# A graph network's first segment sums: every fourth group of one-hots made by ScalarE in place of VectorE

## The diff under test

In the stage `b_*` the fourth one-hots of every round of four groups, those in the last slot of `R`, are no longer made by VectorE with a comparison. ScalarE makes them as relu(1 - |seg - iota|): one Abs for each of the four tiles, two after its copy for the first group of the round and two after that for the second, and one Relu over all four after the copy for the third. The first two Abs wait until the slot's former sums are done. TensorE waits for the fourth groups on a semaphore of ScalarE. The last two of the 110 groups make no full round, and no group of ScalarE falls there.

```diff
+        s_dist0 = sem("s_dist0")
+        s_Ra0 = sem("s_Ra0")
...
-                since(dve, s_sum0, g - SLOTS + 1)
-                own = seg0[:, g * TG:(g + 1) * TG].unsqueeze(2).to_broadcast([P, TG, P])
-                nc.vector.tensor_tensor(R[:, g % SLOTS, :, :], iota[:, :].unsqueeze(1).to_broadcast([P, TG, P]), own,
-                                        ALU.is_equal).then_inc(s_R0, 1)
+                if g % SLOTS < SLOTS - 1:
+                    since(dve, s_sum0, g - SLOTS + 1)
+                    own = seg0[:, g * TG:(g + 1) * TG].unsqueeze(2).to_broadcast([P, TG, P])
+                    nc.vector.tensor_tensor(R[:, g % SLOTS, :, :], iota[:, :].unsqueeze(1).to_broadcast([P, TG, P]),
+                                            own, ALU.is_equal).then_inc(s_R0, 1)
...
                 nc.scalar.copy(vw0[:, g % 2, :, D0:D0 + H0], S0[:, g * TG:(g + 1) * TG, 2:W0P]).then_inc(s_wb, 1)
+                k = g // SLOTS
+                if k * SLOTS + SLOTS - 1 >= NG:
+                    continue
+                if g % SLOTS < 2:
+                    since(act, s_sum0, k * SLOTS)
+                    for j in range(2 * (g % SLOTS), 2 * (g % SLOTS) + 2):
+                        t = (k * SLOTS + SLOTS - 1) * TG + j
+                        done = nc.scalar.activation(R[:, SLOTS - 1, j, :], iota[:, :], ACT.Abs, scale=-1.0,
+                                                    bias=seg0[:, t:t + 1])
+                    done.then_inc(s_dist0, 1)
+                if g % SLOTS == 2:
+                    act.wait_ge(s_dist0, 2 * k + 2)
+                    nc.scalar.activation(R[:, SLOTS - 1, :, :], R[:, SLOTS - 1, :, :], ACT.Relu, scale=-1.0,
+                                         bias=ones[:, 0:1]).then_inc(s_Ra0, 1)
...
-                pe.wait_ge(s_R0, g + 1)
+                if g % SLOTS < SLOTS - 1:
+                    pe.wait_ge(s_R0, g // SLOTS * (SLOTS - 1) + g % SLOTS + 1)
+                else:
+                    pe.wait_ge(s_Ra0, g // SLOTS + 1)
```

## The program it belongs to

```python
h = jnp.maximum(_layernorm(x, axis=-1), 0.0)
q, k, v = (h @ W + b for each of Wq, Wk, Wv)          # (3125, 8, 8)
logits = jnp.sum(q[dst] * k[src], axis=-1) * scale + edge_attr_8
ex = jnp.exp(logits - seg_max[dst])
attn = ex / (segment_sum(ex, dst)[dst] + 1e-16)
out = segment_sum(v[src] * attn[..., None], dst)
x = x + out @ Wo + bo
# then a two-layer graph transformer on the same edges, with 4 heads of width 32
```

## Where the time went without the edit

| | |
|---|---|
| time, median of 3 runs | 2661.87 us (2659.18 to 2666.11) |
| profiled execution, its own time and span | 2666.8 us, 2665.0 us |
| share of the span: PE, DVE, ACT, POOL | 72%, 64%, 42%, 65% |
| stage `b_*`, first to last matmul start | 1253.5 to 1373.0 us, 110 groups |
| L1233 PE matmuls x880 in the stage | 115.3 us busy |
| L1206 DVE one-hots x110 | 75.3 us busy, 684 ns each |
| L1210 DVE products x110 | 46.7 us busy, 424 ns each; 5.1 us of waiting for L1233 |
| L1158 DVE shifts x4 (one ahead of the stage) | 6.9 us busy |
| L1223 ACT copies x110 | 23.9 us busy, 218 ns each; 91.3 us of waiting for L1233 |

### Its profile

The page is one execution under the profiler, slowest core; times in us unless marked ns, Lnnn a source line. Parts: engine busy times, 40 slices in busy tenths (PEclk is TensorE's granted clock), DMA queues, the critical chain, the costliest instruction groups (busy, mean ns, idle before and its releaser), DMA issues.

```text
span 2665.0 us, 36798 instructions
## 1 busy us (share of the span) xinstructions
PE 1930.6 (72%) x10325; PEld 1583.9 (59%) x10325; DVE 1705.2 (64%) x5696; ACT 1106.4 (42%) x2943; POOL 1735.5 (65%) x1769
## 2 busy tenths in 40 slices
PE   6888888842465666652977777777776777877777
PEld 2555555532343444432974777777774777777777
DVE  8777778763589986668974454545446445454545
ACT  6444444420155555540224444444444444444442
POOL 3677777777777777760002777777772777777773
PEclk8555555565588878775988777777777677777775
DMA  2000000013222233230003444444443444444443
GB/s 89 4 5 5 5 5 5 5 29 100 75 80 76 80 76 80 76 51 0 2 1 110 131 127 131 127 132 126 130 124 78 127 130 128 129 129 129 128 123 50
DMA packets 113978, 209.05 MB, mean 78 GB/s; under 512 B 46090, under 2 KB 57164, under 8 KB 113404
## 3 DMA queue, kind: packets, MB, share of 16 engines
q0 software_dynamic: 69504, 146.09, 20.4%
q1 hardware_dynamic: 44284, 60.61, 7.4%
HBM read 192.98 MB, written 13.60 MB: 78 GB/s over the span
## 4 chain that ended last, share of the span: by engine, by line
POOL 46%; PE 18%; issue 17%; DVE 16%; DMA 2%; ACT 1%; DVEq 0%; POOLq 0%
POOL arena L1368 18%; POOL kv L1368 13%; POOL kv L965 12%; PE PS L638 5%; PE PS L1233 4%; PE PS L615 2%; DVE arena L463 2%; POOL sorted_d L698 2%; DVE arena L548 2%; DVE arena L542 2%; PE PS L635 1%; DVE arena L458 1%; DVE work L772 1%; DMA arena<-kv_d,S 1%; PE PS L588 1%
## 5 line engine op out<-in xcount | busy, mean ns | idle before, releaser
L1368 POOL DMA_INDIRECT arena<-kv_d,S x526 | 512.4, 974 | 160.2 <-issue 159.6
L1368 POOL DMA_INDIRECT kv<-kv_d,S x352 | 343.5, 976 | 318.4 <-DMA kv_d<-arena 211.8
L1471 PE MATMUL PS<-work,R 128*128 128x128 f32 x1760 | 511.7, 387 | 35.8 <-DVE work L1403 35.7
L698 POOL DMA_INDIRECT sorted_d<-S,rows x416 | 415.4, 998 | 168.1 <-issue 143.5
L1462 PE MATMUL PS<-arena,work 128*128 x1760 | 358.2, 367 | 228.3 <-DVE work L1387 215.4
L965 POOL DMA_INDIRECT kv<-kv_d,S x439 | 428.6, 976 | 137.4 <-issue 126.1
L1462 PEld LDWEIGHTS PS<-arena,work 128*128 128x128 f32 x1760 | 308.8, 264 | 242.4 <-issue 241.8
L1471 PEld LDWEIGHTS PS<-work,R 128*128 128x128 f32 x1760 | 364.7, 256 | 55.1 <-issue 54.8
L1473 PEld LDWEIGHTS PS<-wts,R 128*128 128x128 f32 x1760 | 359.2, 253 | 0.0
L794 PE MATMUL PS<-kv,work 128*128 128x440 f16 x832 | 219.7, 422 | 151.1 <-DVE work L772 150.2
L1444 ACT ACTIVATE wts<-red 128x16 f32<-128x16 f32 x220 | 47.5, 216 | 632.3 <-DVE red L1395 632.3
(11 more groups left out here) (280 smaller groups left out, 3026.2 us busy)
## 6 DMA issues: line engine op xcount, KB each, us to landing
work<-segT_d SPq DMA_DIRECT2D x165, 256.0 KB, 3.3
kv<-kv_d,S POOLq DMA_INDIRECT x791, 2.7
arena<-kv_d,S POOLq DMA_INDIRECT x526, 2.8
sorted_d<-S,rows POOLq DMA_INDIRECT x416, 2.1
kv_d<-arena SPq DMA_DIRECT2D x12, 512.0 KB, 2.9
sorted_d<-S SPq DMA_DIRECT2D x1, 2200.0 KB, 8.0
S<-sorted_d SPq DMA_DIRECT2D x1, 2040.0 KB, 8.6
work<-in_edge_attr_dram SPq DMA_DIRECT2D x1, 1660.0 KB
```

Of the source, the lines that this page charges most:

```text
L698: gp.indirect_dma_start(out=sorted_d, out_offset=bass.IndirectOffsetOnAxis(ap=rows0[0:n, c:c + 1], axis=0), in_=S0[0:n, c, :], in_offset=N ...
L1368: gp.indirect_dma_start(out=ring[s][:, j, :], out_offset=None, in_=kv1_d[l], in_offset=bass.IndirectOffsetOnAxis(ap=S1[:, t, 1:2], axis=0) ...
L1471: nc.tensor.matmul(PS[:, ds(blocks[g % 3][j] * DM, DM)], R[:, s, j, :], vw[:, n % 3, j, :], start=False, stop=True, skip_group_check=True)
```

## Measured

The edit hardly moved the run time (+0.21%).

The changed kernel is a little slower: 2669.73 us as the median of 15 runs, against 2664.53 us for the kernel before in as many runs, a ratio of 1.0021 (95% interval 1.0013 to 1.0029).

A forecast was written before the change was run, and what follows sets the result against it. TensorE was taken to pace the first layer's sums at 1.00 us a group. A loss of 0.2 us in each of 27 rounds, about 5.5 us, on the kernel before gave 2667 us, between 2656 and 2677 us.

The forecast's parts named there:

- TensorE and not VectorE paces the stage: First layer's sums: TensorE takes 1.00 us a group; the opposite case, VectorE's pace, gives some 9 us less, 2653 us.
- the second copy of a round comes late by two Abs: ScalarE, group 4k+1: copy ends 0.82 us after its releasing sum; TensorE could start at 0.8 us, gets it at 1.0 us.
- this costs 0.2 us in each of 27 rounds: First layer's sums: TensorE's lateness costs 0.2 us, at most 0.4 us, a round; about 5.5 us, up to 10 us.
- The price of the Abs: ScalarE in the first layer's sums: each Abs taken as 0.3 us in a row of four.
- the second pair of Abs and the Relu cost nothing: ScalarE, later in each round: second pair and the 0.72 us Relu end before TensorE wants the fourth one-hot.
- the stage's delay goes on to the end: After the first layer's sums: the delay passes on unchanged, as all later gathers wait for the stage.

## Afterwards

### Why the prediction came out right

The main cause: on ScalarE two Abs stood ahead of the copy of the weights for the second group of each round, a copy whose lateness TensorE bears for only some 0.4 us. The copy started 0.60 us after the sum that releases it, TensorE got the group 0.2 us late, and a round of four groups took 4.19 us in place of 3.98 us. Over 27 rounds that would be 5.7 us; the medians of the two kernels differ by 5.2 us (2669.73 and 2664.53 us). With the Abs moved behind the copy, and nothing else changed, a round took 4.00 us and the kernel 2664.97 us (ratio to the kernel before 1.0011, 1.0001 to 1.0020); with one more Abs ahead of the copy it took 4.46 us and the kernel 2678.72 us.

The forecast was 2667 us, about 5.5 us above a kernel before of 2661.87 us, the median of 3 runs. The kernel after is 5.2 us above a kernel before of 2664.53 us, the median of 15. So the 2.7 us between forecast and result lie in the starting time and not in the effect. The steps of the forecast, one by one:

- That TensorE and not VectorE paces the stage. It was read from ScalarE's copies, which wait for nothing but a sum: they started in the same hundredth as VectorE's products, so both waited for the sum; in the whole stage 95 of the 110 pairs start within 0.02 us of each other. This held. After the change VectorE's 18.4 us less of one-hots stood against 18.4 us more of waiting, a part of it in a stage that had itself become longer. With this relief alone, without any work on ScalarE, the products waited 19.6 us in place of 5.7 us, and the kernel took 2664.99 us (ratio 1.0005, 0.9996 to 1.0014). VectorE was busy for over 90% of the stage before, and yet it was not the limit: TensorE's sums ended its waits.
- That the second copy of a round comes late by two Abs. It was forecast to end 0.82 us after its release, and TensorE to get the group at 1.0 us; the trace has 0.80 us and 1.03 us. With ScalarE's part alone, its results thrown away, the loss stayed whole (2671.66 us, a round of 4.18 us), so TensorE's lateness does not come from waiting for the one-hots that ScalarE delivers; that it is the place in the queue shows in the copy that starts on time once the Abs stand behind it.
- That this costs 0.2 us in each of 27 rounds. In sum this came out, but by luck, as two errors nearly cancel: the weight loads have the gap in 22 rounds and not in 27, and it is 0.26 us long there, 5.8 us in all.
- The price of the Abs came from the same operation in the later layers: 0.3 us each in a row. This held: 0.60 us for two, 0.89 us for three. The Trainium skill's page "ScalarE: Activation LUTs" (What ACT_TABLE_LOAD costs) has about 280 ns + 0.833 ns for each element of a row for an operation whose bias is a pointer, and an overlap of about 93 ns between operations in a row. By the page that is an estimate of 387 ns for one Abs over 128 elements and 0.59 us for two ahead of the copy; the trace agrees, with 386 ns before, 393 ns after and 0.60 us.
- That the second pair of Abs and the Relu cost nothing. The Relu was done at 1350.88 us in the round shown, and TensorE's sum of the third group, ahead of the fourth, was out at 1351.89 us. The second pair did delay the third copy, which started 0.32 us behind its product (median), but all 22 gaps stand ahead of second groups and none ahead of a third or fourth. This held.
- That the stage's delay goes on to the end. In the profiles the stage took 3.31 us longer and began 0.62 us earlier, and the span grew by 2.7 us: nothing behind it gave the delay back. The same shows between two other kernels: with the relief of VectorE alone the sums were done at 1370.3 us, with three Abs ahead of the copy at 1382.8 us, and the rest of the span was 1294.0 and 1293.8 us.
- What the forecast left out is the granted clock of TensorE behind the shifts' pauses and at the stage's start, which alone moved the profiled stage by some 2 us (0.75 us in the first round, 1.29 us behind the first shift), so that the two profiles differ by 3.31 us in the stage, less than the 5.7 us of the rounds. It lies inside the range that was given and does not come from the change as far as the runs show: the rounds behind a shift that ran at the low clock were those behind the first and second in the kernel before, behind the second after the change, and behind the third where ScalarE's added work ran with its results thrown away.

How a lateness on TensorE is read: the matmul rows put only 0.2 us down to ScalarE's copies in the changed kernel, while the weight loads had 22 more gaps, of 0.2 to 0.3 us. The Trainium skill's page "Perfetto Trace Analysis" (Per-engine timelines) says that the end of a TensorE instruction in the profile is an estimate and not an observation; the trace agrees, since the gap of 0.28 us in the weight loads at 1349.76 us has no idle time of the matmuls beside it. With three Abs ahead of the copy the gap at 1350.62 us is 0.61 us in the weight loads and 0.45 us in the matmuls.

### What to carry to other kernels

Before work is moved to an idle engine, look at which of its small operations the pacing engine waits for, and how late each may come: here ScalarE was idle for most of the stage, and a slack of some 0.4 us at one copy decided the outcome (an estimate from three rows: a copy 0.60 us late cost 0.21 us a round, one 0.89 us late 0.48 us, and one 0.23 us late nothing). Put the added work directly behind such an operation, in the time before its next release, and not ahead of it. And if an engine's waits end with another engine's results, taking work off it yields waiting; measure that with the relief alone before paying for it elsewhere.

### What the runs showed of the hardware

TensorE's granted clock after pauses of nearly the same length was not always the same. Windows of the kernel before (length, busy PE, PEld, DVE, ACT, POOL, PEclk, the granted clock in parts of full speed, DMA, GB/s), behind the second shift, where TensorE had stood idle for 1.54 us, and behind the third, after 1.41 us:

```profile
1304.60:1306.40 1.80, 1.80 (x9) 1.80 (x10) 1.33 (x3) 0.00 (x0) 0.00 (x0) 0.56 0.00 0
1306.50:1308.10 1.60, 1.60 (x9) 1.60 (x9) 0.99 (x2) 0.18 (x1) 0.00 (x0) 0.50 0.00 0
1308.20:1312.00 3.80, 3.80 (x33) 3.66 (x33) 3.80 (x8) 0.84 (x4) 0.00 (x0) 1.00 0.02 4
1339.30:1343.00 3.70, 3.70 (x30) 3.59 (x31) 3.70 (x9) 0.65 (x3) 0.00 (x0) 1.00 0.00 0
```

Behind the second shift its first two groups, of 1.9 and 1.7 us, had a granted clock of 0.56 and 0.50, half clock, 1.2 GHz, in all but a little of the first, and then it was granted full clock, 2.4 GHz; behind the third it was at full clock from the start. In the profile before, the rounds behind the three shifts took 5.19, 5.22 and 3.84 us, after the change 3.90, 5.25 and 3.79 us. Where ScalarE's added work ran with its results thrown away they took 3.92, 3.76 and 5.24 us, behind pauses of 1.59, 1.59 and 1.41 us, so the length of the pause doesn't sort them. So one profile of a kernel with such pauses carries some 1.4 us of chance for each of them, and a difference of a few microseconds is better read from the undisturbed rounds and the medians than from two spans.
